# Layer 2's keys and values projected behind the first experts; the second experts write weighted rows by index, which are loaded whole at the end

## The chip, the cores and the metric

The kernel runs on one core of one Trainium2 chip. The engines are TensorE (PE in the profile; PEld is its weight load), VectorE (DVE), ScalarE (ACT), GpSimd (POOL) and SyncE (SP), which here only issues DMAs. The metric is the device time of one execution in microseconds, as the median of several runs.

## The reference

Two layers work on x, 8 × 256 tokens of 256 numbers. Each is a cross-attention over the same context, with 16 heads, and a mixture of experts, both added to x:

```python
x = x + _L0_xattn_ref(_layernorm(x), ctx, ctx, mask, ...)
x = x + _L0_ffn_ref(_layernorm(x), ...)   # 8 experts, 2 per token, LayerNorm at the end
x = x + _L1_xattn_ref(_layernorm(x), ctx, ctx, ...)
x = x + _L1_ffn_ref(_layernorm(x), ...)   # 32 experts, 4 per token, and one shared expert
```

The second mixture is the one that is rewritten. Each token chooses 4 of 32 experts, with weights that add up to 1; an expert takes at most cap = 320 choices, the later ones are dropped:

```python
dest = jnp.where(keep, fe * cap + pos, E * cap)
xe = xp[buf_tok].reshape(E, cap, DIM)
h = silu(einsum('ecd,edh->ech', xe, w1)) * einsum('ecd,edh->ech', xe, w3)
out = einsum('ech,ehd->ecd', h, w2) * buf_w.reshape(E, cap, 1)
y = jnp.zeros((N + 1, DIM)).at[buf_tok].add(out.reshape(E * cap, DIM))[:N]
z = silu(xf @ sw1) * (xf @ sw3) @ sw2
return y + z
```

## The kernel before, in words

The 2048 tokens lie in 16 tiles of 128 partitions; two tiles are a batch (B = 8 batches). The program is a row of blocks, and a block ends for all engines together: constants, the first layer's keys, values and queries, `attention` 0, `place_first`, `experts_first`, `combine_first`, `attention` 1, `experts_second`, `combine_second`. In a block every engine runs its own list of instructions in the order in which they are written, and waits on semaphores. `in_steps(engine, n, [(lag, f), ...])` writes such a list: in step s it calls each f in the order given for item s − lag.

Products that must be exact to fp32 are made from upper and lower halves: ScalarE copies a tile into the reduced type (`..._high`), VectorE or GpSimd subtracts that copy from the tile (`..._low`), and TensorE adds three products.

**Keys and values** (`KeysAndValues`): `load` fetches a batch's context (L219), `project` makes keys and values on TensorE (L241, L247), `high` copies the upper half of the keys on ScalarE (L260), `low` subtracts the lower half (L273) and copies the values (L282) on VectorE, and `store` writes 512 KB of keys (L225) and 512 KB of values (L227) to memory, where `attention` reads them. For layer 2 all this stands in `place_first`, beside GpSimd's 32 indirect writes that scatter the tokens to the first experts' slots (L1530) and SP's loads of the first experts' tables (7 MB).

**combine_first** gathers each token's two rows (GpSimd, L1753), weighs and normalises them on VectorE (L1771 to L1810) with an inverse root from GpSimd, and makes layer 2's queries (`Queries`): mean and variance of the new x on VectorE (L313, L317), their inverse root on GpSimd (L322), transposes and products on TensorE, halves on ScalarE and VectorE (L344), stores on SP (L398). VectorE's list has one step per tile, and within it first the mixture's stages and then, once in two steps, the queries'.

**experts_second** runs 32 experts of 320 slots. Per expert, SP loads three weights (w1, w3, w2, L1976) and the slots' rows (L1985, L1987); TensorE turns the rows (L2026), multiplies by w1 and w3 (`F.up`), and by w2 (`F.down`, both L1886); ScalarE makes upper halves (L1911, L2050, L2053, L1924) and silu (L1918); VectorE the lower half of the rows (L1930), the gate (L1938), its lower half (L1943) and a copy of y (L2077, L2078); GpSimd the lower halves of w1 and w3 together (L2005) and of w2 (L2008). ScalarE's queue stores y to `slots_out1`. In TensorE's list a step is: turn(s), up(s − 1), down(s − 2); an `up` waits for the weights' and rows' lower halves.

**combine_second** computes the shared expert batch by batch on the same engines, and gathers for each of the 16 tiles four rows per token on GpSimd (L2112), which VectorE weighs and adds to x (L2138). SP stores a tile when it is done (L2103).

## Time and profile before

| | before |
|---|---|
| median of the runs | 1297.8 us (1297.43 to 1299.87, 3 runs) |
| the profiled execution's own time | 1303.47 us |
| its span | 1301.7 us, 22338 instructions |
| TensorE busy | 974.9 us (75%), mean granted clock 0.859 |
| VectorE busy | 716.4 us (55%) |
| ScalarE, GpSimd busy | 449.6 us (35%), 450.2 us (35%) |
| moved by DMA | 181.09 MB, mean 139 GB/s |

The blocks follow each other in the span: constants to 22 us, first projections to 98, attention 0 to 344, placing (with keys and values) to 415, first experts to 587, first combine to 700, attention 1 to 966, second experts to 1206, last combine to 1301.7. A share of busy time over the whole span is a mean over blocks of different kinds, so each block is read by itself: which engine is busy in it, and where that engine is not, which wait ends last. A row of the timeline gives the start in us, the length in us, the engine, the line of the kernel, what is written from what, and in brackets how long the engine stood idle before and what ended that. An engine's name with q (SPq) is its queue of DMA issues.

### The profile page before, as it was taken

The numbers are of one execution on the slowest core, as the hardware profiler recorded it, in microseconds if no ns is written. First come the engines' busy times: TensorE is split into PE (matmuls) and PEld (weight loads), VectorE is DVE, ScalarE is ACT, GpSimd is POOL, SyncE is SP. The second block draws the span as 40 slices with busy tenths as digits, with TensorE's granted clock in tenths as the row PEclk, the third lists the DMA queues.
The fourth block names the chain that finished last, engine by engine and source line by source line (L and its number), as shares of the span: only waits on it lengthen the run. The fifth ranks groups of instructions, "written<-read, shape, count | busy, mean of one in ns | idle before, by whom it ended". The sixth has DMA issues, their size and how long they took to land. (4 is left out here: it accounts for less than half of the span.)

```text
span 1301.7 us, 22338 instructions
## 1 busy us (share of the span) xinstructions
PE 974.9 (75%) x6036; PEld 777.8 (60%) x6066; DVE 716.4 (55%) x2068; ACT 449.6 (35%) x912; POOL 450.2 (35%) x421
## 2 busy tenths in 40 slices
PE   3919999998465999990262998888509999998651
PEld 2816777775343666670241776666308999998551
DVE  3525666663411666655764568777614555554464
ACT  1401444444000444440020455445205555554310
POOL 1062010001270111117618003344445555553776
PEclk9965999998686999995565799899758999999885
DMA  6857878852296122212136655462137666672343
GB/s 207 291 148 156 183 164 194 199 133 78 95 378 233 55 65 64 64 45 85 57 129 89 91 94 110 97 122 76 44 103 238 217 214 209 207 225 72 93 124 117
DMA packets 132973, 181.09 MB, mean 139 GB/s; under 512 B 15216, under 2 KB 113208, under 8 KB 129840
## 3 DMA queue, kind: packets, MB, share of 16 engines
q1 hardware_dynamic: 104976, 137.35, 40.0%
q0 software_dynamic: 9216, 24.93, 6.1%
q10 hardware_dynamic: 18720, 18.10, 4.2%
q8 instruction: 27, 0.44, 0.2%
q14 instruction: 34, 0.28, 0.1%
HBM read 109.00 MB, written 71.30 MB: 139 GB/s over the span
## 5 line engine op out<-in xcount | busy, mean ns | idle before, releaser
L850 DVE TENSOR_REDUCE neg_max<-ps_s 128x2 f32<-128x512 f32 x256 | 171.6, 687 | 112.0 <-PE ps_s L686 109.9
L994 ACT ACTIVATE probs<-ps_p 128x512 f32<-128x512 f32 x256 | 150.8, 597 | 196.9 <-PE ps_p L715 193.0
L686 PE MATMUL ps_s<-k_stack,q_stack 65*128 65x256 f32 x512 | 140.5, 376 | 62.5 <-DMA q_stack<-qd 56.0
L715 PE MATMUL ps_p<-q_stack,k_stack 67*128 67x256 f32 (+1 forms) x512 | 132.6, 345 | 0.0
L686 PEld LDWEIGHTS ps_s<-k_stack,q_stack 65*128 65x128 f32 x512 | 102.6, 224 | 45.6 <-issue 29.1
L1195 POOL TENSOR_TENSOR m_rstd<-m_var,minus_half 128x2 f32<-128x2 f32 x16 | 11.4, 713 | 308.1 <-DVE m_var L1189 308.1
L2005 POOL TENSOR_TENSOR m_w_low<-m_w,m_w_high 128x1024 fp32r<-128x1024 f32 x32 | 77.2, 2412 | 107.1 <-ACT m_w_high L2050 107.1
L715 PEld LDWEIGHTS ps_p<-q_stack,k_stack 67*128 67x128 f32 (+1 forms) x512 | 105.6, 206 | 11.9
L1637 ACT ACTIVATE ht<-ps_m0ht,m_ln 128x128 f32<-128x128 f32 x160 | 60.3, 458 | 71.7 <-PE ps_m0ht L1608 71.7
L1690 POOL TENSOR_TENSOR h_rstd<-h_var,minus_half 128x1 f32<-128x1 f32 x40 | 21.7, 543 | 167.1 <-DVE h_var L1669 167.1
L1600 PE MATMUL ps_m0h<-m_w,xgt 128*128 x160 | 78.0, 611 | 0.4 <-issue 0.4
L1938 DVE TENSOR_TENSOR gated<-ps_m1b,silu 128x320 f32<-128x320 f32 (+1 forms) x80 | 37.7, 478 | 73.6 <-ACT silu L1918 73.2
L1616 PE MATMUL ps_m0y<-m_w,ht 128*128 x320 | 75.9, 380 | 0.8 <-ACT ht L1637 0.8
L241 PE MATMUL ps_k<-ctx,wk 128*128 128x256 f32 x128 | 39.0, 459 | 47.7 <-ACT wk L457 22.4
L734 PE MATMUL ps_vt<-probs,v 128*32 128x256 f32 x1024 | 73.4, 407 | 1.0 <-ACT probs L994 1.0
L2112 POOL DMA_INDIRECT z_rows<-slots_out,slot_read x64 | 65.4, 1021 | 20.9 <-issue 19.2
L1425 POOL DMA_INDIRECT slots_in<-m_xn,slot x64 | 62.9, 983 | 21.5 <-issue 21.5
L1616 PEld LDWEIGHTS ps_m0y<-m_w,ht 128*128 128x128 f32 x320 | 57.7, 190 | 7.7 <-issue 1.4
L711 PE MATMUL ps_p<-neg_max_t,one_head 128*128 128x512 f32 x128 | 61.7, 482 | 0.2 <-ACT probs L994 0.2
L2026 PE MATMUL ps_m1x<-ident,xe 128*128 128x128 f32 (+1 forms) x192 | 38.4, 290 | 30.6 <-DMA xe<-slots_in 30.6
L241 PEld LDWEIGHTS ps_k<-ctx,wk 128*128 128x128 f32 x128 | 28.5, 230 | 54.7 <-issue 36.8
L365 PE MATMUL ps_xt<-ident,xn 128*128 128x128 f32 x64 | 12.7, 334 | 61.4 <-DVE xn L330 61.4
(252 smaller groups left out, 2488.4 us busy)
## 6 DMA issues: line engine op xcount, KB each, us to landing
m_w<-in_m_w SPq DMA_DIRECT2D x96, 256.0 KB, 3.3
k_stack<-kd SPq DMA_DIRECT2D x96, 128.0 KB, 3.9
q_stack<-qd SPq DMA_DIRECT2D x96, 128.0 KB, 5.5
slots_in<-zero_row SPq DMA_DIRECT2D x8, 1280.0 KB, 8.3
kd<-k_parts SPq DMA_DIRECT2D x32, 256.0 KB, 3.6
vd<-v_ones SPq DMA_DIRECT2D x16, 512.0 KB, 4.8
qd<-q_parts SPq DMA_DIRECT2D x32, 256.0 KB, 2.5
v<-vd SPq DMA_DIRECT2D x16, 512.0 KB, 4.6
```

The lines of the kernel that those rows point to most:

```text
L241: last = nc.tensor.matmul(self.ps_k[u][:, m], c[f"wk{l}"][:, k, m * P:(m + 1) * P], ctx[:, k], start=k == 0, stop=k == KT - 1)
L686: last = nc.tensor.matmul(bank[:, qt], QS[u][0:ROW_PAD + 1, n, qt * P:(qt + 1) * P], KS[u][0:ROW_PAD + 1, n], start=not masked, stop=not m ...
L711: nc.tensor.matmul(bank[:], SEL[:, h % HH], MT[:, h // HH].unsqueeze(1).broadcast_to([P, TB, S]), start=not masked, stop=False)
L715: last = nc.tensor.matmul(bank[:, kt], KS[u][0:rows, h, kt * P:(kt + 1) * P], QS[u][0:rows, h], start=in_rows and not masked, stop=not mas ...
L734: last = nc.tensor.matmul(ps_v[j * HV:(j + 1) * HV, 0:S], V[u][:, kt, h], PT[:, h % NP, kt], start=kt == 0, stop=kt == TB - 1)
L850: nc.vector.tensor_reduce(NMAX[u][:, :, n], ps_s[n % 2][:], AX.X, ALU.max, negate=True).then_inc(reduced, 1)
L994: nc.scalar.activation(PT[:, h % NP], ps_p[h % 2][:], ACT.Exp).then_inc(probs_done, 1)
L1425: self.nc.gpsimd.indirect_dma_start(table, bass.IndirectOffsetOnAxis(ap=self.slot[u][:, k, t:t + 1], axis=0), self.xn[u][:, t], None, boun ...
L1600: last = nc.tensor.matmul(ps_h[u % 2][:], xt[u % 2][:, k], W1[:, bass.ds(e, 1), k].rearrange("p o h -> p (o h)"), start=k == 0, stop=k == ...
L1616: last = nc.tensor.matmul(ps_y[u % 2][:, 0:D], ht[u % 2][:, k], W2[:, bass.ds(e, 1), k].rearrange("p o h -> p (o h)"), start=k == 0, stop= ...
L2005: nc.gpsimd.tensor_tensor(upw[1][u % 2][:], w[u][:, 0:2], upw[0][u % 2][:].bitcast(fp32), ALU.subtract)\
L2112: nc.gpsimd.indirect_dma_start(yk[t % NB][:, k], None, c["slots_out1"], bass.IndirectOffsetOnAxis(ap=SLOT[:, k, t:t + 1], axis=0))\
```

## The change

Five things are changed. (1) Layer 2's keys and values leave `place_first` and go into `combine_first`; VectorE's `kv.low` stands between the mixture's stages and the queries' mean. (2) Each row that is scattered to a slot of the second experts takes 16 numbers more along: the token's number, its four experts and their weights. (3) In `experts_second`, VectorE works out from these each slot's weight and the row of its result (`weigh`), ScalarE copies y times that weight (`copy_y`), and GpSimd writes it by index to `expert_parts` (`add_rows`), 8192 rows by choice and token, and spare rows for empty slots. Of the weights' lower halves, w1's stays on GpSimd, those of w3 and w2 go to VectorE (`split`). (4) `expert_parts` is cleared during `attention` 1, where the shared expert's weights are loaded and split too. (5) `combine_second` is gone: the shared expert follows in `experts_second`'s block, and per batch SP loads the four parts whole (1 MB, three buffers), GpSimd adds them in pairs (L2123 of the change) and VectorE adds the pairs and x.

```diff
+                ext = self.xn[u][:, :, D:D + 1 + 2 * K]
+                nc.vector.tensor_copy(ext[:, :, 0:1], self.c["token"][:, at].unsqueeze(2))
+                nc.vector.tensor_scalar(ext[:, :, 1:1 + K], self.idxf[:].rearrange("p k t -> p t k"), 1.0, None, ALU.add)
+                nc.vector.tensor_copy(ext[:, :, 1 + K:1 + 2 * K], self.wt[:].rearrange("p k t -> p t k"))
...
-            in_steps(sp, B, [(0, on(sp, kv.load)), (0, expert), (2, on(sp, kv.store))])
-            kv.end(sp)
...
+            in_steps(sp, E0, [(0, expert)])
...
-            kv.begin_dve(dve)
-            in_steps(dve, B, [(0, on(dve, kv.low))])
...
-            for b in range(B):
-                q.store(sp, b, b % 2)
+            in_steps(sp, B, [(0, on(sp, kv.load)), (1, on(sp, kv.store)), (5, on(sp, q.store))])
...
-            in_steps(pe, B, [(0, on(pe, q.transposes)), (1, on(pe, q.project))])
+            in_steps(pe, B, [(0, on(pe, kv.project)), (2, on(pe, q.transposes)), (3, on(pe, q.project))])
...
+                b = batch_of(s - LAG_LOW_KV)
+                if b is not None:
+                    kv.low(dve, b, b % 2)
...
+    def clear_parts(self, sp, b):
+        if isinstance(b, int) and b == 0:
+            sp.wait_ge(self.zeros_set, 1)
+        rows = self.c["parts"][1:1 + K1 * N].rearrange("(b p n) d -> b p (n d)", b=B, p=P)
+        sp.dma_start(rows[bass.ds(b, 1)].rearrange("o p (n d) -> (o p) n d", n=2), self.zeros[:].unsqueeze(1).broadcast_to([P, 2, 4 * D]))\
+            .then_inc(self.parts_cleared, 16)
...
+            def load_parts(b):
+                for k in range(K1):
+                    at = 1 + k * N + b * S
+                    sp.dma_start(Z[b % NZ][:, k], c["parts"][at:at + S].rearrange("(t p) d -> p t d", p=P)).then_inc(z_loaded[b], 16)
+
+            for b in range(NZ):
+                load_parts(b)
+            out = d["out"].rearrange("(t p) d -> p t d", p=P)
+            for b in range(B):
+                sp.wait_ge(z_added, b + 1)
+                sp.dma_start(out[:, b * TB:(b + 1) * TB], X[:, b * TB:(b + 1) * TB]).then_inc(done, 16)
+                if b + NZ < B:
+                    load_parts(b + NZ)
...
                 pool.wait_ge(w_high, e * 2 + 1)
-                nc.gpsimd.tensor_tensor(upw[1][u % 2][:], w[u][:, 0:2], upw[0][u % 2][:].bitcast(fp32), ALU.subtract)\
-                    .then_inc(w_low, 1)
-                pool.wait_ge(w_high, e * 2 + 2)
-                nc.gpsimd.tensor_tensor(dnw[1][u][:], w[u][:, 2], dnw[0][u][:].bitcast(fp32), ALU.subtract).then_inc(w_low, 1)
-
-            in_steps(pool, E1, [(0, split)], NB)
-            pool.wait_ge(F.shared_high, 1)
-            nc.gpsimd.tensor_tensor(F.shared_parts[1][:], F.shared[:], F.shared_parts[0][:].bitcast(fp32), ALU.subtract)\
-                .then_inc(F.shared_low, 1)
...
+            def add_rows(e, u):
...
+                nc.gpsimd.tensor_tensor(hold[:, u:u + 1], one, one, ALU.mult).then_inc(y_freed, 1)
+                for s, (at, n) in enumerate(SLOT_TILES):
+                    nc.gpsimd.indirect_dma_start(c["parts"], bass.IndirectOffsetOnAxis(ap=row[u][0:n, s:s + 1], axis=0),
+                                                 ys[u][0:n, s], None, bounds_check=ROWS1 - 1, oob_is_err=False)\
+                        .then_inc(row_sent[u], 16)
+
+            in_steps(pool, E1, [(0, split), (3, add_rows)], NB, first=2)
+            for b in range(B):
+                pool.wait_ge(z_loaded[b], 16 * K1)
+                z = Z[b % NZ]
+                for k in (0, 2):
+                    nc.gpsimd.tensor_tensor(z[:, k], z[:, k], z[:, k + 1], ALU.add).then_inc(z_paired, 1)
 
...
+            def copy_y(e, u):
+                act.wait_ge(F.down_made, e + 1 + NB)
+                act.wait_ge(meta, (e + 1 + NB) * METAS)
+                act.wait_ge(y_freed, e + 1)
+                for s, (at, n) in enumerate(SLOT_TILES):
+                    ins = nc.scalar.activation(ys[u][0:n, s], F.ps_y[0:n, s // 2, s % 2 * D:s % 2 * D + D], ACT.Copy,
+                                               scale=share[u][0:n, s:s + 1])
+                ins.then_inc(F.y_copied, 1)
...
+            def split(e, u):
+                dve.wait_ge(w_high, e * 2 + 1)
+                nc.vector.tensor_tensor(upw[1][u % 2][:, 1], w[u][:, 1], upw[0][u % 2][:, 1].bitcast(fp32), ALU.subtract)\
+                    .then_inc(w23_low, 1)
+                dve.wait_ge(w_high, e * 2 + 2)
+                nc.vector.tensor_tensor(dnw[1][u][:], w[u][:, 2], dnw[0][u][:].bitcast(fp32), ALU.subtract).then_inc(w23_low, 1)
+
...
+            def weigh(e, u):
...
+                nc.vector.scalar_tensor_tensor(mine[:], experts, expert, weights, ALU.is_equal, ALU.mult).then_inc(meta, 1)
+                nc.vector.scalar_tensor_tensor(part[:], experts, expert, c["choice_row"][:], ALU.is_equal, ALU.mult).then_inc(meta, 1)
+                nc.vector.scalar_tensor_tensor(empty[:], token_in[:, :, 0], 0.0, c["spare"][:, u], ALU.is_equal, ALU.mult).then_inc(meta, 1)
...
+                nc.vector.tensor_reduce(share[u][:], mine[:], AX.X, ALU.add).then_inc(meta, 1)
...
+                               (0, split), (1, weigh)], NB)
...
+            def add_chosen(b):
+                dve.wait_ge(z_paired, 2 * b + 2)
+                at = slice(b * TB, (b + 1) * TB)
+                z = Z[b % NZ]
+                nc.vector.tensor_tensor(z[:, 0], z[:, 0], z[:, 2], ALU.add).then_inc(z_first, 1)
                 dve.wait_ge(F.y_copied, E1 + b + 3)
-
-            def add_chosen(t):
...
-def combine_second(p, c, F):
...
-        def _(pool):
-            for t in range(NT):
-                if t >= NB:
-                    pool.wait_ge(added, K1 * (t - NB + 1))
-                for k in range(K1):
-                    nc.gpsimd.indirect_dma_start(yk[t % NB][:, k], None, c["slots_out1"],
-                                                 bass.IndirectOffsetOnAxis(ap=SLOT[:, k, t:t + 1], axis=0))\
-                        .then_inc(gathered[t % NB], 16)
```

VectorE in the second experts, one expert of the unrolled list (xet_low is the lower half of the rows, gated_low that of the gate; ye is y; m_w_low are lower halves of weights). Before:

```order
L1930 TENSOR_TENSOR xet_low_11533<-ps_m1x,xet_high_11531 128x640
L1938 TENSOR_TENSOR gated_11536<-ps_m1b,silu_11534 128x320 x2
L1943 TENSOR_TENSOR gated_low_11540<-gated_11536,gated_high_11538 128x640
L2077 COPY ye_11563<-ps_m1y 128x512
L2078 COPY ye_11563<-ps_m1y 64x256
```

Now:

```order
L1991 TENSOR_TENSOR xet_low_11661<-ps_m1x,xet_high_11659 128x640
L1999 TENSOR_TENSOR gated_11664<-ps_m1b,silu_11662 128x320 x2
L2004 TENSOR_TENSOR gated_low_11668<-gated_11664,gated_high_11666 128x640
L2194 TENSOR_TENSOR m_w_low_11680<-m_w_11676,m_w_high_11678 128x512
L2197 TENSOR_TENSOR m_w_low_11688<-m_w_11676,m_w_high_11684 128x512
L2207 SCALAR_TENSOR_TENSOR weight_mine<-xe_11691,count 128x12
L2208 SCALAR_TENSOR_TENSOR choice_mine<-xe_11691,count,choice_row 128x12
L2209 SCALAR_TENSOR_TENSOR slot_empty<-xe_11691,spare 128x3
L2211 TENSOR_REDUCE weight_slot_11696<-weight_mine 128x3
L2213 TENSOR_REDUCE slot_offset<-choice_mine 128x3
L2215 TENSOR_TENSOR slot_token<-slot_empty,xe_11691 128x3
L2217 TENSOR_TENSOR sum_row_11705<-slot_token,slot_offset 128x3
```

The copies of y are gone from behind the lower half of the gate; in their place stand two splits of weights and the seven small steps of the slots' weights and rows.

GpSimd in the same place. Before, two experts:

```order
L2008 TENSOR_TENSOR m_w_low_11555<-m_w_11543,m_w_high_11551 128x512
L2004 ISA
L2005 TENSOR_TENSOR m_w_low_11548<-m_w_11544,m_w_high_11546 128x1024
L2007 REGISTER_ALU
L2008 TENSOR_TENSOR m_w_low_11556<-m_w_11544,m_w_high_11552 128x512
```

Now, two experts:

```order
L2100 TENSOR_TENSOR m_w_low_11680<-m_w_11674,m_w_high_11678 128x512
L2112 TENSOR_TENSOR rows_hold<-minus_half 1x1
L2114 DMA expert_parts<-ye_11709,sum_row_11705 9473x256 x3
L2100 TENSOR_TENSOR m_w_low_11679<-m_w_11675,m_w_high_11677 128x512
L2112 TENSOR_TENSOR rows_hold<-minus_half 1x1
L2114 DMA expert_parts<-ye_11710,sum_row_11706 9473x256 x3
```

Two subtractions per expert have become one of a third of the size, a step on one number and three indirect writes.

SP in the first combine (ctx is the context, kd, vd and qd are the stored keys, values and queries). Before, only the queries' stores:

```order
L398 DMA qd<-q_parts_6915 128x2x256 x2
L398 DMA qd<-q_parts_6916 128x2x256 x2
L398 DMA qd<-q_parts_6915 128x2x256 x2
L398 DMA qd<-q_parts_6916 128x2x256 x2
L398 DMA qd<-q_parts_6915 128x2x256 x2
```

Now, from the first of these stores:

```order
L229 DMA kd<-k_parts_6714 128x2x256 x2
L231 DMA vd<-v_ones_6716 128x1024
L402 DMA qd<-q_parts_6725 128x2x256 x2
L1053 UNCONDITIONAL_BRANCH
L223 DMA ctx_6712<-in_ctx 128x512
L229 DMA kd<-k_parts_6715 128x2x256 x2
L231 DMA vd<-v_ones_6717 128x1024
L402 DMA qd<-q_parts_6726 128x2x256 x2
L223 DMA ctx_6713<-in_ctx 128x512
```

The loads of the last two batches' context stand behind the first two batches' stores of queries.

## Rows read from the trace of the kernel before

**Rows 1.** Windows by stage: length, busy PE, PEld, DVE, ACT, POOL (instructions), PE clock, DMA share, GB/s.
```profile
344.00:415.00 71.00, 36.80 (x129) 29.01 (x129) 17.40 (x59) 5.38 (x17) 31.41 (x32) 0.79 0.88 313
587.00:700.00 113.00, 29.01 (x96) 21.77 (x96) 70.66 (x220) 9.83 (x24) 63.23 (x61) 0.59 0.28 83
966.00:1206.00 240.00, 222.24 (x1536) 205.80 (x1536) 114.16 (x192) 120.52 (x194) 118.92 (x67) 0.96 0.62 197
1206.00:1301.70 95.70, 44.75 (x288) 42.82 (x288) 52.86 (x104) 15.43 (x32) 68.78 (x65) 0.75 0.38 110
```

**Rows 2.** Timeline, 389 to 416: GpSimd, VectorE, SP. Start, length, engine, line, what.
```profile
389.62 0.98 POOL L1530 DMA_INDIRECT slots_in<-xn_all,slot  x1 [0.30 <-issue]
...
406.86 0.76 DVE L273 TENSOR_TENSOR k_parts<-ps_k,k_parts 128x256 fp32r<-128x256 f32 x2 [4.19 <-ACT k_parts L260]
407.53 0.75 DVE L282 COPY v_ones<-ps_v 128x256 f32<-128x256 f32 x2
408.30 0.89 SPq L225 DMA_DIRECT2D kd<-k_parts  x2
409.23 0.49 SPq L227 DMA_DIRECT2D vd<-v_ones  x1
...
413.35 2.17 SPq L1574 DMA_DIRECT2D xg<-slots_in  x4
```

**Rows 3.** Timeline, 625 to 635: GpSimd and VectorE in the first combine.
```profile
625.72 0.81 POOL L322 TENSOR_TENSOR rstd<-var,minus_half 128x2 f32<-128x2 f32 x1 [1.58 <-DVE var L317]
...
631.02 0.48 DVE L1771 SCALAR_TENSOR_TENSOR ffn<-y_rows,choice_weight,xn_all 128x256 f32<-128x256 f32 x1 [1.69 <-DMA y_rows<-slots_out,slot]
...
634.56 0.81 POOL L322 TENSOR_TENSOR rstd<-var,minus_half 128x2 f32<-128x2 f32 x1 [1.58 <-DVE var L317]
```

**Rows 4.** Timeline, 1090 to 1092: VectorE and TensorE in the second experts.
```profile
1090.01 0.82 DVE L1943 TENSOR_TENSOR gated_low<-gated,gated_high 128x640 fp32r<-128x640 f32 x1 [0.80 <-ACT gated_high L1924]
1090.75 0.68 DVE L2077 COPY ye<-ps_m1y 128x512 f32<-128x512 f32 x1
1091.18 0.42 PE L1886 MATMUL ps_m1a<-xet_high,m_w_high 128*128 128x320 f32 x1
```

**Rows 5.** One line, L2112: ns min/median/max, first and last start.
```profile
L2112 POOL DMA_INDIRECT z_rows<-slots_out,slot_read x64: 952/957/1462, 1211.1 to 1294.7; - x64
```

**Rows 6.** Timeline, 652 to 659: VectorE in the first combine.
```profile
652.81 0.75 DVE L344 TENSOR_TENSOR q_parts<-ps_q,q_parts 128x256 fp32r<-128x256 f32 x2
...
657.99 0.23 DVE L313 BATCH_NORM_AGGREGATE mean_var<-x_stats 128x2 f32<-128x6 f32 x2
```

**Rows 7.** DMA issues: KB each, median us from issue to landing.
```profile
qd<-q_parts SPq DMA_DIRECT2D x32, 256.0 KB, 2.5
...
ctx<-in_ctx SPq DMA_DIRECT2D x16, 256.0 KB, 6.0
```

**Rows 8.** Timeline, 20 to 32: TensorE, one batch's keys.
```profile
28.60 1.89 PE L241 MATMUL ps_k<-ctx,wk 128*128 128x256 f32 x8
```

**Rows 9.** Waits of TensorE, 700 to 966: us in total, times, longest.
```profile
PE ps_s L686 <- DMA q_stack<-qd: 29.2, 3, 28.3
```

**Rows 10.** One line, L1930, the shared batches' shape.
```profile
L1930 DVE TENSOR_TENSOR xet_low<-xn_turned,xet_high x8: 680/691/770, 1211.1 to 1257.8; 128x512 fp32r<-128x512 f32 x8
```

**Rows 11.** Timeline, 993 to 996 and 1217 to 1219: GpSimd and VectorE.
```profile
993.57 1.30 POOL L2008 TENSOR_TENSOR m_w_low<-m_w,m_w_high 128x512 fp32r<-128x512 f32 x1
994.33 1.22 DVE L1943 TENSOR_TENSOR gated_low<-gated,gated_high 128x640 fp32r<-128x640 f32 x1 [0.87 <-ACT gated_high L1924]
...
1217.45 0.95 POOL L2112 DMA_INDIRECT z_rows<-slots_out,slot_read  x1 [0.30 <-issue]
1217.93 0.69 DVE L1943 TENSOR_TENSOR gated_low<-gated,gated_high 128x512 fp32r<-128x512 f32 x1 [0.76 <-ACT gated_high L1924]
```

**Rows 12.** Timeline, 1202 to 1204: VectorE, the last expert's rows.
```profile
1203.04 0.41 DVE L2078 COPY ye<-ps_m1y 64x256 f32<-64x256 f32 x1
```

**Rows 13.** Timeline, 1224 to 1227: TensorE, a shared batch's start.
```profile
1225.43 0.39 PE L1886 MATMUL ps_m1a<-xet_high,m_shared_high 128*128 128x256 f32 x1 [1.24 <-DVE gated L1938]
```

More of the change, by code:

```diff
@@ L484, in first_projections, with attention @@
     kv.psum.close()
-def attention(p, c, l, R, fill):
+def attention(p, c, l, R, fill, F=None):
     nc = p.nc
@@ L592, in _ @@
             R.begin_pool(pool)
+            if F:
+                nc.gpsimd.memset(F.zeros[:], 0.0).then_inc(F.zeros_set, 1)
             def batch(b, u):
+                if F and isinstance(b, int) and b == 1:
+                    F.low_shared(pool)
                 if exists(b, -2) and l == 1:
@@ L989, in batch @@
             def batch(b, u):
+                if F and isinstance(b, int) and b == 1:
+                    F.high_shared(act)
                 for h in range(H):
@@ L1020, in attention, with in_steps @@
     psum.close()
-def in_steps(engine, n, stages, unroll=2):
+def in_steps(engine, n, stages, unroll=2, first=1):
     most = max(lag for lag, _ in stages)
-    first = (most + unroll - 1) // unroll
+    first = max(first, (most + unroll - 1) // unroll)
     last = n // unroll
@@ L1954, in experts_second @@
     start = p.top
+    Z = [p.sb(f"expert_parts{n}", [P, K1, TB, D], fp32) for n in range(NZ)]
+    past = p.top
+    p.top = start
     w = [p.sb(f"m1_w{u}", [P, 3, KT, D], fp32) for u in range(NB)]
+    p.top = max(p.top, past)
     upw = F.parts("m1_w13", [P, 2, KT, D], 2)
     dnw = F.parts("m1_w2", [P, KT, D], NB)
-    xe = [p.sb(f"xe{u}", [P, NS, D], fp32) for u in range(NB)]
+    xe = [p.sb(f"xe{u}", [P, NS, D + EXT], fp32) for u in range(NB)]
+    mine = p.sb("weight_mine", [P, NS, K1], fp32)
+    share = [p.sb(f"weight_slot{u}", [P, NS], fp32) for u in range(NB)]
+    part = p.sb("choice_mine", [P, NS, K1], fp32)
+    empty, offset, token = (p.sb("slot_" + n, [P, NS], fp32) for n in ("empty", "offset", "token"))
+    hold = p.sb("rows_hold", [1, NB], fp32)
+    row = [p.sb(f"sum_row{u}", [P, NS], int32) for u in range(NB)]
     ys = [p.sb(f"ye{u}", [P, NS, D], fp32) for u in range(NB)]
@@ L2150, in _ @@
                     F.low_gated(dve, E1 + s - 1, (s - 1) % 2, S)
-                if s >= 3:
-                    for t in range((s - 3) * TB, (s - 2) * TB):
-                        add_chosen(t)
+                if s >= 4:
+                    add_chosen(s - 4)
+    psum.close()
     F.psum.close()
@@ L2199, in program @@
         routing = Routing(p, c, 1, E1, K1)
+        shared = Gated(p, c)
         kept = p.top
-        attention(p, c, 1, routing, None)
+        attention(p, c, 1, routing, None, shared)
         p.top = kept
-        shared = Gated(p)
+        shared.open()
         experts_second(p, c, routing, shared)
-        combine_second(p, c, shared)
         p.stack.close()
```

223 lines of the change are left out of this document (130 added, 93 removed).

## Prediction

> **What bounds the kernel now.** I read the profile from the stages inward. The windows by stage come first [rows 1]: TensorE is the bound only where it is busy nearly all the time, which of the four stages that the change rewrites is so in the second experts (222 of 240 us). In the other three it is not: while the first mixture's rows are placed (71 us) the DMA share is 0.88, while they are combined (113 us) TensorE is busy 29 us and VectorE 71, and in the last combine (96 us) GpSimd is busiest, 69 us. So I looked in each for the wait that ends last.
>
> Placing: GpSimd issues its last scattered row group at 389.62, done at 390.60, but the stage goes on until SP has issued the last store of layer 2's keys and values (409.23 + 0.49), and the first load of the experts follows at 413.35 [rows 2]. The 19 us between are keys and values alone.
>
> First combine: a loop through three engines, not a busy engine. VectorE's first multiply waits 1.69 us for gathered rows, GpSimd's inversion waits 1.58 us for VectorE's variance, and the next gathers are queued behind that inversion. It comes round every 634.56 − 625.72 = 8.84 us, once per batch [rows 3].
>
> Second experts: TensorE starts an expert's first product at 1091.18 with no idle time before it. VectorE has issued the lower half of the gated rows of the expert before and begins to copy y at 1090.75 [rows 4]. The two are 0.43 us apart: anything put between them that takes longer stops TensorE.
>
> Last combine: 64 gathers on GpSimd, 0.957 us each and 0.30 to the next, from 1211.1 to 1294.7 [rows 5, 11], that is 64 × 1.26 = 81 us of the 95.7.
>
> **The change, part by part.** The sum is made against the profiled execution, 1303.5 us, which stands 5.7 above the median of the runs, 1297.8.
>
> *Placing without keys and values.* The stage then ends with the scatters. I keep the same way from the end to the next load (409.72 to 413.35, 3.6 us) though a scatter's landing may be shorter than that of the store: 409.72 − 390.60 = 19.1. I take **−19**; between −17, if the tables' loads that were queued among the keys and values hold it, and −21. They should not: 7 MB at the stage's 313 GB/s [rows 1] are 23 us, done before 380.
>
> *Keys and values in the first combine.* Their matmuls and their upper halves lie on TensorE and ScalarE, which are idle most of that stage [rows 1]. Their lower halves go to VectorE, in every second step, between the mixture's steps and the mean and variance that GpSimd waits for: inside the loop. Two subtractions and two copies take 406.86 to 407.53 and as much again [rows 2], 1.34 us; × 8 batches = 10.7 (six in the loop, two in the part after the gathers, where VectorE has no gaps). Nothing covers it, since VectorE and GpSimd wait for each other there.
> The loads add to it. On SP the context loads of batches 6 and 7 are behind the stores of the first two batches of queries, which wait for VectorE. The first of these queries is done at 652.81 + 0.75, and the lower half that needs batch 6's keys comes at 657.99 [rows 6]. Between them must fit two store issues and a load issue (1.3), the load's landing (2.5 to 6.0 [rows 7]; I take 3, as the stage's DMA share is 0.28), the keys' matmuls (1.89 [rows 8]) and the upper half (0.7, as the lower one of that size), 6.9 us in 4.4, and then the values' matmuls. That makes VectorE wait about 3.1 us, twice: 6.3 (2 to 10 by the two landings). The 1 MB that each batch now stores beside the gathers I price at 2.5 (nothing, if they share the engines without loss, to 7, if each of 8 batches delays its gathers by half a landing). Together **+19.5**, from +11 to +28.
>
> *Constants and routing.* Two index rows and three conversions more at the start, before the loads: **+0.7**. The rows of the second mixture grow from 1024 to 1088 bytes: nothing, since 6% more of a transfer of some 3 us is hidden in four buffers.
>
> *Second attention.* It gains 8 MB of zeros and the shared experts' weights. The only wait for a DMA there is the queries' at its start (28.3 us at the longest [rows 9]). What stands before that moves only if the zeros are ahead of it on SP, and they are issued after the batch's own loads. **+1**; 0 to 4.
>
> *Second experts.* Two of three weight splits move from GpSimd to VectorE, straight behind the lower half of the gated rows, and the next expert's first product waits for the first of them. A subtraction of this size out of SBUF takes 0.691 [rows 10]. So TensorE may start at 1090.75 + 0.69 and a handover of up to 0.15, that is 1091.59, where it started at 1091.18: 0.41 late, 0.28 with a handover of 0.02 (VectorE's end at 408.28, SP's issue at 408.30 [rows 2]). I take 0.36 for each of 31 experts: **+11**, from 9 to 13 by these two, 0 if the start of TensorE has room I don't see, 20 if the seven small steps of the weights (some 1.5 us at about 0.2 each; two independent ones take 0.23 [rows 6]) also push the next gate. Otherwise VectorE has room: copying y leaves it (0.68 [rows 4] and 0.41 [rows 12]), two splits and the small steps come (2.9). GpSimd gets one split of 1.30 [rows 11] and three indirect writes of about 1.26 [rows 5], 5.1 us and a small step ahead of them, in a period of 7.2. ScalarE copies y in place of issuing stores.
>
> *Last combine.* The 64 gathers and their adds go. The shared experts follow the last expert without a change of block: copies of y end at 1203.45 [rows 12], then an upper and a lower half (0.69 each [rows 10]): TensorE starts near 1204.9, before the time of the first gather, 1211.1. TensorE's busy time per shared batch is 44.75 / 8 = 5.6 at a granted clock of 0.75 [rows 1]; waits of 1.24 for the gate [rows 13] come to it, and I set them against faster matmuls in a stage that now follows a busy TensorE (0.96 in the experts). Eight batches end near 1250. The fifth batch's sum, which frees the buffer for the last batch's parts, comes near 1247; then four loads (about 5.5 with their issue), two pair sums on GpSimd (2 × 1.30 [rows 11]), two adds on VectorE (1.4) and the last store. End at 1259.5 instead of 1301.7: **−42**. Between −36 (pair sums that collide with VectorE) and −44.
>
> Sum: −19 + 19.5 + 0.7 + 1 + 11 − 42 = −28.8. Profiled execution about 1274.7, median about **1269**.
>
> **Where a rule is weighed.** In the trace, a gather that began at 1217.45 and took 0.95 did not hold up the two-input subtraction that VectorE began at 1217.93 (0.69 us, as always); a split on GpSimd from 993.57 to 994.87 did: the lower gated half took 1.22 where it took 0.82 at 1090.01 [rows 4, 11]. The Trainium skill, page "SBUF — State Buffer", section "Who interferes with whom", says that a VectorE instruction with two SBUF inputs contends with a GpSimd instruction that reads SBUF, and that the one issued first holds the port for the whole instruction. By that rule the splits now on VectorE and the indirect writes now on GpSimd would block each other; the trace agrees for GpSimd's split, and not for its gathers. By the page's rule the sum would be that of the third rival, 1298 or more; by the gather's row it is 1269.
>
> **The rivals.**
> *More cover than I see (−46, about 1252).* VectorE's and SP's waits in the combine overlap with the loop's own waits (1.58 and 1.69 us a batch [rows 3]), so keys and values cost 11, and the 0.4 us in the second experts disappear (0 to 5) if TensorE's start has room that the timeline doesn't show. For it: these waits exist. Against: the loop has no slack, so its waits move along.
> *Keys and values cost more than their place gave back (about 1283).* With the stores among the gathers the combine grows by 28, the experts by 15: −19 + 28 + 0.7 + 2 + 15 − 42 = −15. For it: the landing of a context load was 6.0 us in the loaded stage [rows 7]. Against: the share of DMA here is 0.28.
> *Slower: the indirect writes hold up VectorE.* Place: the second experts, lower gated half and first split, both two-input and both at a time when a write now runs. Price: at most the 0.96 of a write for each, 1.9 us an expert, 31 × 1.9 = 59, giving 1269 + 59 = 1328. It decides from 0.93 us an expert on (28.8 / 31), that is about one full block each: 1298. For it: the 1.22 above. Against: the gather of [rows 11]. In the forecast's own case GpSimd waits instead, and it has over 1 us an expert to spare.
>
> **How the numbers follow.** Forecast as worked out (1262 to 1277): 0.46. More cover: 0.25, from 1246 to 1262. Dearer keys and values: 0.19, from 1277 to 1297. The port against VectorE: 0.07, above 1295. The rest, 0.03, is a gain eaten whole at no place that I can name. The range of 1246 to 1290 holds the first, nearly all of the second and most of the third, 0.81 with the edges. A measurement of this kernel can tell 0.2%, 2.6 us. Faster by more: 0.46 + 0.25 + 0.17 = 0.88; within it 0.04 (the upper edge of the third case, half of the rest); slower 0.08 (the port, the other half).
>
> **What would show it.** The first load of the first experts 19 us earlier; the combine 130 to 141 us long instead of 113, with VectorE's variance in odd steps 1.3 us later and a wait for context loads before its 14th to 16th kv step; in the second experts TensorE idle 0.3 to 0.4 us before each expert's first product, put down to VectorE's weight split, and VectorE's subtractions of 0.69 unstretched; a tail after the last expert of 56 us with no GpSimd gathers. I am wrong if the period of an expert stays at that of before or passes 8 us, if the combine grows by less than 10 or over 30, or if the tail waits for the loads of the parts.

## The result and the profile after

The changed kernel takes 1283.85 us (median of 4 runs, 1280.56 to 1287.27) where the one before takes 1297.62 in the same comparison: ratio 0.9898, 95% interval 0.9861 to 0.9935. It is 13.8 us faster, where 28.8 were forecast. The time lies in the range (1246 to 1290) and has the sign of the forecast, but the gain is a little less than half of it. A second measurement of the same kernel (in the experiments, under the keys and values) gave 17.6 us. The profiled execution after took 1287.27 us, its span is 1285.2 us, 16.5 less than before.

Runs of one kernel differ by 7 us and more here, so below, stages of profiled executions are compared. How well a stage repeats is seen in the profiles of the experiments whose edit doesn't touch it: the time to the first experts' first load lies between 391.1 and 397.6 us, the first combine between 117.0 and 119.6, attention 1 between 284.5 and 290.9, the second experts between 240.0 and 243.3, and the rest to the end between 65.7 and 67.4. A difference of 2 or 3 us in one of these stages can therefore be chance. Of the kernel before there is one profile.

The stages are cut at five places of the timeline. Before, besides [rows 2] (the first row, GpSimd's first scatter, is for the placing further down):

```profile
349.74 1.20 POOL L1530 DMA_INDIRECT slots_in<-xn_all,slot  x1 [12.93 <-DVE slot L1514]
...
588.21 0.34 SPq L1730 DMA_DIRECT2D m_ln_gb<-in_m_ln_g  x1
...
685.53 0.35 SPq L642 DMA_DIRECT2D gate<-in_m_gate_w  x1
...
976.03 1.90 PE L2026 MATMUL ps_m1x<-ident,xe 128*128 128x128 f32 x6 [28.13 <-DMA xe<-slots_in]
...
1202.12 0.28 PE L1886 MATMUL ps_m1y<-m_w_high,gated_low 128*64 128x256 f32 x1
```

After, the same places (GpSimd's first and last scatter, SP's first load of each stage, TensorE's first turn; the last row is the first product of the shared expert, 2.57 us after the last product of the last expert, which so ends at 1217.76; before that was 1202.12 + 0.28):

```profile
348.74 1.23 POOL L1557 DMA_INDIRECT slots_in<-xn_all,slot  x1 [13.28 <-DVE slot L1543]
...
388.67 0.97 POOL L1557 DMA_INDIRECT slots_in<-xn_all,slot  x1 [0.30 <-issue]
394.37 25.60 SPq L1601 DMA_DIRECT2D xg<-slots_in  x12
...
568.05 0.34 SPq L1758 DMA_DIRECT2D m_ln_gb<-in_m_ln_g  x1
...
687.35 0.35 SPq L650 DMA_DIRECT2D gate<-in_m_gate_w  x1
...
977.46 1.90 PE L2136 MATMUL ps_m1x<-ident,xe 128*128 128x128 f32 x6 [28.00 <-DMA xe<-slots_in]
...
1220.33 0.55 PE L1947 MATMUL ps_m1a<-xet_high,m_shared_high 128*128 128x256 f32 x1 [2.57 <-issue]
```

| stage | before | after | difference | forecast |
|---|---|---|---|---|
| to the first experts' first load | 413.35 | 394.37 | −19.0 | −19 + 0.7 |
| first experts | 174.9 | 173.7 | −1.2 | 0 |
| first combine | 97.3 | 119.3 | +22.0 | +19.5 |
| attention 1 | 290.5 | 290.1 | −0.4 | +1 |
| second experts, first turn to last product | 226.4 | 240.3 | +13.9 | +11 |
| from there to the end | 99.3 | 67.4 | −31.9 | −42 |
| sum | 1301.7 | 1285.2 | −16.5 | −28.8 |

The windows of four of these stages after (columns as in [rows 1]):

```profile
343.50:394.40 50.90, 0.36 (x1) 0.18 (x1) 4.46 (x20) 0.22 (x1) 31.46 (x32) 0.50 0.64 227
568.00:687.30 119.30, 63.38 (x224) 49.41 (x224) 77.07 (x252) 15.10 (x40) 49.36 (x56) 0.76 0.48 161
977.50:1217.80 240.30, 224.91 (x1536) 206.35 (x1536) 146.82 (x416) 154.50 (x287) 147.11 (x155) 0.98 0.60 186
1217.80:1285.20 67.40, 38.18 (x288) 36.44 (x288) 34.30 (x56) 16.72 (x35) 26.41 (x22) 0.87 0.52 165
```

VectorE is the busiest engine of the first combine, with 77 us of 119. In the second experts TensorE is still the bound, but with 224.9 busy us in 240.3 it has stood still for 15. At the end GpSimd fell from 69 to 26 us, as intended.

Four places in detail. In the first combine the loop comes round every 627.04 − 616.15 = 10.89 us instead of 8.84 [rows 3], and VectorE waits for the keys' upper halves of batches 6 and 7, and for the last values:

```profile
616.15 0.48 DVE L1801 SCALAR_TENSOR_TENSOR ffn<-y_rows,choice_weight,xn_all 128x256 f32<-128x256 f32 x1 [2.41 <-DMA y_rows<-slots_out,slot]
...
627.04 0.48 DVE L1801 SCALAR_TENSOR_TENSOR ffn<-y_rows,choice_weight,xn_all 128x256 f32<-128x256 f32 x1 [2.41 <-DMA y_rows<-slots_out,slot]
...
651.41 0.76 DVE L277 TENSOR_TENSOR k_parts<-ps_k,k_parts 128x256 fp32r<-128x256 f32 x2 [3.27 <-ACT k_parts L264]
...
662.46 0.75 DVE L277 TENSOR_TENSOR k_parts<-ps_k,k_parts 128x256 fp32r<-128x256 f32 x2 [3.34 <-ACT k_parts L264]
...
664.55 0.76 DVE L286 COPY v_ones<-ps_v 128x256 f32<-128x256 f32 x2 [1.34 <-PE ps_v L251]
```

In the second experts, one write of GpSimd and VectorE's and TensorE's rows at one expert's start, two of TensorE's waits in this stage (us in total, times, longest), and GpSimd's split of w1, which comes once per expert:

```profile
1199.49 0.82 DVE L2004 TENSOR_TENSOR gated_low<-gated,gated_high 128x640 fp32r<-128x640 f32 x1 [0.81 <-ACT gated_high L1985]
1199.76 1.34 POOL L2114 DMA_INDIRECT expert_parts<-ye,sum_row  x1 [0.30 <-issue]
1200.23 0.68 DVE L2194 TENSOR_TENSOR m_w_low<-m_w,m_w_high 128x512 fp32r<-128x512 f32 x1
1201.04 0.41 PE L1947 MATMUL ps_m1a<-xet_high,m_w_high 128*128 128x320 f32 x1 [0.24 <-DVE m_w_low L2194]
```

```profile
PE ps_m1a L1947 <- DVE m_w_low L2194: 7.9, 28, 0.3
PE ps_m1a L1947 <- issue: 4.2, 3, 2.4
```

```profile
1181.22 1.29 POOL L2100 TENSOR_TENSOR m_w_low<-m_w,m_w_high 128x512 fp32r<-128x512 f32 x1 [1.70 <-ACT m_w_high L2164]
...
1202.79 1.29 POOL L2100 TENSOR_TENSOR m_w_low<-m_w,m_w_high 128x512 fp32r<-128x512 f32 x1 [1.69 <-ACT m_w_high L2164]
```

TensorE starts 0.24 us after the wait begins, behind the split of w3 and nothing else; 28 of 31 experts have this wait, 0.28 each. The split itself takes its 0.68, though a write of GpSimd runs beside it (from 1199.76 for 1.34 us, where the median of the writes is 1.00). The last and the fourth-last of GpSimd's splits are 21.57 us apart, 7.19 per expert, where the period was 6.83.

At the end (the fifth batch's last add, the loads it frees, the last pair sums, the last add and store; then the end of the block, which the profile calls DRAIN, in GpSimd's and SP's queues: its length in ns three times, and where it begins. It begins in the queue while the engine still works on what stands before it):

```profile
1264.74 0.69 DVE L2235 TENSOR_TENSOR x_res<-x_res,expert_parts 128x512 f32<-128x512 f32 x1
...
1265.88 2.04 SPq L2078 DMA_DIRECT2D expert_parts<-expert_parts  x4
...
1273.91 2.48 POOL L2123 TENSOR_TENSOR expert_parts<-expert_parts 128x512 f32<-128x512 f32 x2 [4.45 <-DMA expert_parts<-expert_parts]
...
1277.22 0.69 DVE L2235 TENSOR_TENSOR x_res<-x_res,expert_parts 128x512 f32<-128x512 f32 x1
1277.94 0.37 SPq L2085 DMA_DIRECT2D out_x<-x_res  x1
```

```profile
L2046 POOLq DRAIN  x1: 11095/11095/11095, 1273.9 to 1273.9; - x1
...
L2046 SPq DRAIN  x1: 7/7/7, 1280.2 to 1280.2; - x1
```

The output's last store has landed when SP reaches its end, at 1280.2. GpSimd's end begins in its queue at 1273.9 and takes 11.1 us, to 1285.0. Its last sum is done at 1276.39, so that 8.6 us remain in which nothing computes, and 4.8 of them lie behind all other engines.

### The profile page after: what moved, and what is told of

The parts are those of the page before. It is cut to its first block and busy times, and to the rows that moved or that the text cites. A ratio compares the mean times of both kernels' runs of the same rounds, so it can differ in the third digit from the quotient of the medians.

```text
span 1285.2 us, 22869 instructions
## 1 busy us (share of the span) xinstructions
PE 963.6 (75%) x6036; PEld 766.2 (60%) x6066; DVE 729.4 (57%) x2261; ACT 486.0 (38%) x1008; POOL 442.8 (34%) x472
## 5 line engine op out<-in xcount | busy, mean ns | idle before, releaser
L2114 POOL DMA_INDIRECT expert_parts<-ye,sum_row x96 | 104.8, 1092 | 25.1 <-issue 25.1
L2100 POOL TENSOR_TENSOR m_w_low<-m_w,m_w_high 128x512 fp32r<-128x512 f32 x32 | 42.2, 1318 | 74.2 <-ACT m_w_high L2164 74.2
L1687 DVE TENSOR_TENSOR hs<-ps_m0h,m_b1b 128x512 f32<-128x512 f32 x40 | 27.6, 691 | 66.0 <-PE ps_m0h L1627 62.8
L725 PE MATMUL ps_p<-neg_max_t,one_head 128*128 128x512 f32 x128 | 61.3, 479 | 0.2 <-ACT probs L1010 0.2
```

Of the source, the lines that this page charges most:

```text
L725: nc.tensor.matmul(bank[:], SEL[:, h % HH], MT[:, h // HH].unsqueeze(1).broadcast_to([P, TB, S]), start=not masked, stop=False)
L2114: nc.gpsimd.indirect_dma_start(c["parts"], bass.IndirectOffsetOnAxis(ap=row[u][0:n, s:s + 1], axis=0), ys[u][0:n, s], None, bounds_check=R ...
```

## The experiments

Each kernel is the changed one with the edit shown or named. Times are medians of 5 or 6 runs. The kernel before, run in the same comparison, lay at 1298.28 (first four kernels), 1300.71 (the next four) and 1299.02 (the last two). The changed kernel lay at 1283.85 in the comparison of the result (ratio 0.9898) and at 1280.63 in that of the first four (ratio 0.9876); these four are set against the second, and otherwise the ratios are compared. Stages are those of one profiled execution each.

**The split of w3 ahead of the gate.**

```diff
+            def split_second(e, u):
                 dve.wait_ge(w_high, e * 2 + 2)
                 nc.vector.tensor_tensor(dnw[1][u][:], w[u][:, 2], dnw[0][u][:].bitcast(fp32), ALU.subtract).then_inc(w23_low, 1)
...
-            in_steps(dve, E1, [(0, lambda e, u: F.low_x(dve, e, u % 2, ps_x[:, :, 0:CAP], CAP)),
+            in_steps(dve, E1, [(0, lambda e, u: F.low_x(dve, e, u % 2, ps_x[:, :, 0:CAP], CAP)), (0, split),
                                (1, lambda e, u: F.gate(dve, e, u % 2, CAP)), (1, lambda e, u: F.low_gated(dve, e, u % 2, CAP)),
-                               (0, split), (1, weigh)], NB)
+                               (0, split_second), (1, weigh)], NB)
```

> The changed kernel with one step of VectorE's list moved: the split of w3 stands ahead of the gate instead of behind the gate's lower half; the split of w2 stays. Theory (the split behind the lower half of the gate is what stops TensorE before each expert): TensorE's wait on the weight split (7.9 us in 28 waits) goes, the period falls from 7.18 to about 6.85 us, and the time falls by 10 to 12 us, to about 1273. Rival (the period is set by GpSimd's three indirect writes or by ScalarE's copies of y): the wait changes its name, the period stays at 7.1 to 7.2 and the time within 2 us of 1284.

Measured: 1267.02 us, ratio 0.9765 (0.9737 to 0.9793), 13.6 us less than the change. The second experts take 226.2 us, what they took before the change; TensorE's wait on the weight split is gone. The gain in the stage, 14.1 us, is more than the wait's 7.9; the three waits of "issue" (4.2) are gone too, and the only one left, of 2.6, is the start of the shared expert:

```profile
PE ps_m1a L1947 <- issue: 2.6, 1, 2.6
```

So the whole +13.9 hung on this one place in the list. GpSimd's and VectorE's splits now run at the same time:

```profile
1154.85 0.69 DVE L2194 TENSOR_TENSOR m_w_low<-m_w,m_w_high 128x512 fp32r<-128x512 f32 x1
1154.90 1.80 POOL L2100 TENSOR_TENSOR m_w_low<-m_w,m_w_high 128x512 fp32r<-128x512 f32 x1 [1.02 <-ACT m_w_high L2164]
```

VectorE's subtraction takes its 0.69, GpSimd's takes 1.80 instead of 1.29 (median of its 32: 1.79). GpSimd has the time: the stage is as short as before.

**The last pair sums on VectorE.**

```diff
-            for b in range(B):
+            for b in range(B - 1):
                 pool.wait_ge(z_loaded[b], 16 * K1)
...
             def add_chosen(b):
+                if b == B - 1:
+                    dve.wait_ge(z_loaded[b], 16 * K1)
+                    for k in (0, 2):
+                        nc.vector.tensor_tensor(Z[b % NZ][:, k], Z[b % NZ][:, k], Z[b % NZ][:, k + 1], ALU.add).then_inc(z_paired, 1)
```

> The changed kernel with the last batch's two pair sums on VectorE instead of GpSimd, all others left. Theory (GpSimd's end of the block takes some 8.6 us after its last instruction, about 0.083 us for each of the 104 indirect DMAs that it issued in this block, and so ends 5 us after the output's last store has landed): GpSimd's end comes 7 us earlier and is hidden, the time falls by 5 to 6.5 us, to about 1278. Rival (the end is set by the last store of the output): only the faster sums count, 1 to 1.3 us, so about 1283.

Measured: 1277.46 us, ratio 0.9838 (0.981 to 0.9866), 3.2 us less than the change. From the last expert to the end it takes 60.9 us, where four profiles without the edit lie between 65.7 and 67.4: 4.8 to 6.5 less. GpSimd's last sum now ends at 1268.70, its end 8.55 us later, at 1277.25, beside SP's:

```profile
L2046 POOLq DRAIN  x1: 11753/11753/11753, 1265.5 to 1265.5; - x1
...
L2046 SPq DRAIN  x1: 7/7/7, 1277.7 to 1277.7; - x1
```

**Keys and values back beside the scatters.**

> The changed kernel with layer 2's keys and values back beside the scatters of the first mixture, as before the change; all else of the change stays. Theory (the move freed 19 us there and cost 22 us behind the first experts): the time falls by 2 to 4 us, to about 1281. Rival (the move pays, as the forecast's other bound had it, since the combine would be longer for other reasons): the time rises by 5 us or more.

Measured: the kernel that ran is the changed kernel, line for line; the move back is not in it, so neither the theory nor the rival was tried. What it gives is a second measurement of the changed kernel: 1280.63 us, ratio 0.9876 (0.9846 to 0.9907), 17.6 us less than the kernel before. The 3.2 us between the two measurements of one kernel are an example of what medians of different comparisons differ by. What the move of keys and values is worth by itself can only be read from the stages: placing is 18.0 us shorter (below), the first combine 19.7 to 22.3 us longer (117.0 to 119.6 in six profiles, 97.3 before). That it gains nothing as it stands is likely, but no run shows it.

**The context loads ahead of the query stores.**

```diff
-            in_steps(sp, B, [(0, on(sp, kv.load)), (1, on(sp, kv.store)), (5, on(sp, q.store))])
+            in_steps(sp, B, [(0, on(sp, kv.load)), (2, on(sp, kv.store)), (6, on(sp, q.store))])
```

> The changed kernel with SP's list in the first combine reordered: keys and values are stored one step later and the queries one step later, so that the context loads of the last two batches are no longer behind the first two batches' query stores. Theory: VectorE's two waits of 3.3 us for the keys' upper half and 1.5 us for the values go, the combine falls from 119 to 111 or 113 us and the time by 6 to 8 us, to about 1277. Rival (these waits are the price of slow TensorE matmuls or of a busy DMA, not of the queue): they stay above 2 us each and the time within 2 us of 1284.

Measured: 1276.65 us, ratio 0.9835 (0.9805 to 0.9864), 4.0 us less than the change. The combine takes 112.6 us, where six profiles without the edit lie between 117.0 and 119.6, and of VectorE's 8.1 us of waits for keys and values 2.4 are left:

```profile
DVE k_parts L277 <- ACT k_parts L264: 2.2, 2, 1.9
DVE v_ones L286 <- PE ps_v L251: 0.2, 1, 0.2
```

Batch 6's context load now stands ahead of all query stores, batch 7's still behind the first one, but TensorE waits for neither. The 1.9 us that are left come after ScalarE has stood still 4.5 us for a store of queries, before it makes the keys' upper half.

**Four buffers for the parts.**

```diff
-    NZ = 3
+    NZ = 4
...
-    p.top = max(p.top, past)
+    p.top = p.top
```

> The changed kernel with four buffers for the parts instead of three; they lie over the experts' weights and the split weights, all read by then. Theory (at the end the last batch's load waits for the fifth batch's sum, which frees its buffer): the load is issued 5.7 us earlier, behind the fourth batch's sum, the last pair sums come some 3 to 5 us earlier, and GpSimd's end, 8.6 us behind them, with them: 3 to 6 us less, about 1279. Rival (the 8 MB are limited by the DMA engines and not by the buffer): less than 2 us.

Measured: 1278.03 us, ratio 0.9808 (0.9772 to 0.9844); from the last expert to the end 61.1 us, where without the edit it is 65.7 to 67.4. The last load had waited for a buffer. GpSimd's last sum ends at 1268.91 and the program 8.8 us later, so GpSimd's end is still what ends last.

**One indirect write per expert.**

```diff
-    ADDS = NS * 16
+    ADDS = 16
...
-                for s, (at, n) in enumerate(SLOT_TILES):
+                for s, (at, n) in enumerate(SLOT_TILES[:1]):
```

> The changed kernel with one indirect write per expert instead of three; two of three groups of 128 result rows are not written and missing from the output. Theory (GpSimd's end of a block takes 0.083 us for each indirect DMA it issued in it): with 40 instead of 104 in the last block it takes 3.3 instead of 8.6 us, GpSimd is done just before the last store has landed, and the time falls by 4.5 to 5.5 us, to about 1279. TensorE's period of 7.18 us per expert stays, as the writes do not hold up VectorE. Rival for the end (its length does not depend on their number): no change at the end. Rival for the experts (the writes do hold VectorE, or GpSimd sets the period): the period falls by 0.1 us or more, 3 us or more in all.

This kernel leaves out two of three groups of result rows; it serves for timing only. Measured: 1275.32 us, ratio 0.9802 (0.9765 to 0.9839). Its profiled span is 12.4 us shorter than that of the change. Of these, 6.1 lie behind the last expert (61.3 us instead of 67.4; 4.4 to 6.1 against all four profiles without the edit), and 5.5 in attention 1 and 2.3 in the first combine, which the edit doesn't touch and which vary by as much from run to run. The last pair of sums on GpSimd and its end:

```profile
1266.28 2.48 POOL L2123 TENSOR_TENSOR expert_parts<-expert_parts 128x512 f32<-128x512 f32 x2 [3.00 <-DMA expert_parts<-expert_parts]
```

```profile
L2046 POOLq DRAIN  x1: 5868/5868/5868, 1266.2 to 1266.2; - x1
```

The sums are done at 1268.76 and the end at 1272.07, 3.31 us later, where 8.6 had been: 0.083 us for each of 40 indirect DMAs (32 writes and 8 scatters of the routing), as for each of 104. The second experts take 240.7 us, and TensorE's waits on the split are the same 28 and 7.9 us. So these writes neither hold up VectorE nor set the period.

**Three edits together** (split ahead, last pairs on VectorE, loads ahead).

> The changed kernel with three edits together: the split of w3 ahead of the gate, the last batch's pair sums on VectorE, and the context loads ahead of the query stores. Theory (three separate places, one behind the other in time): the gains of 16.8, 6.4 and 7.2 us add up to 30 within 4, about 1254. Rival (they share a cause or uncover each other's cover): less than 24, above 1260.

Measured: 1259.0 us, ratio 0.9674 (0.9638 to 0.971). By the medians that is 24.9 less than the result's 1283.85, between the two expectations; by the ratios (0.9898 and 0.9876, less 0.9674, of 1298) 29 and 26, since this comparison's kernel before was slower. By stages it is 6.4 in the combine, 14.8 in the experts and 6.9 at the end, 28.1 together, which is what the three edits alone gave there (6.7, 14.1 and 6.5). The three places add up.

**The three edits, with four buffers and the values copied on ScalarE.** Of the edit, the new part for ScalarE:

```diff
+    def copy_values(self, act, b, u):
+        act.wait_ge(self.projected, b * 2 + 2 + 4)
+        for t in range(TB):
+            heads = self.ps_v[u][:, t].rearrange("p (h e) -> p h e", h=H)
+            ins = self.nc.scalar.activation(self.vv[u][:, t, :, 0:DH], heads, ACT.Copy)
+        ins.then_inc(self.v_emptied, 1)
```

> The three edits with four buffers for the parts, and the copies of layer 2's values moved from VectorE to ScalarE in the first combine. Theory: the copies are half of what keys and values add to VectorE in the loop, 0.67 us for each of 8 batches, 5.4; the fourth buffer lets the last sum follow the last shared batch, 4 to 5. Together 8 to 11 below the three edits, about 1244. Rival (ScalarE's copies delay its inverse halves of the queries, and the loop keeps its length): at most 5 below them.

Measured: 1255.85 us, ratio 0.9655 (0.961 to 0.9701), by the medians 3.2 us less than the three edits and not the 8 to 11 expected. The copies give what they should, 107.9 us for the combine instead of 112.9. The fourth buffer gives nothing on top of the last pairs on VectorE: 60.8 us to the end instead of 60.5. VectorE's steps of 0.69 us beside GpSimd's pair sums are longer here:

```profile
1214.62 1.12 DVE L2013 TENSOR_TENSOR gated_low<-gated,gated_high 128x512 fp32r<-128x512 f32 x1 [0.70 <-ACT gated_high L1994]
1215.56 3.01 POOL L2132 TENSOR_TENSOR expert_parts<-expert_parts 128x512 f32<-128x512 f32 x2 [0.37 <-DMA expert_parts<-expert_parts]
1215.66 1.78 DVE L2247 TENSOR_TENSOR expert_parts<-expert_parts 128x512 f32<-128x512 f32 x1
1217.55 1.58 DVE L2250 TENSOR_TENSOR x_res<-x_res,expert_parts 128x512 f32<-128x512 f32 x1
```

**Three buffers again.**

> The last kernel (three edits, values copied on ScalarE, four buffers) with three buffers again. In it VectorE's two-input steps of 0.69 us took 1.12 to 1.78 us four times beside GpSimd's pair sums. Theory (the fourth buffer only lets GpSimd's sums fall together with VectorE's steps, one engine's whole instruction waiting for the other's): the stretch from the last expert to the end stays within 1.5 us of 60.8, and the time within 3 us of 1256. Rival (the fourth buffer pays at the end): the stretch grows by 3 us or more.

Measured: 1253.46 us, ratio 0.964 (0.9612 to 0.9668); 60.4 us to the end, as the theory has it. Its reason isn't shown, since three of VectorE's steps are longer with three buffers too (1.60 to 1.77). By the median it is the fastest, about 46 us below the kernel before, but the measurements don't tell it from the kernels ahead of and behind it here (0.9655 and 0.9658).

**All pair sums on VectorE.**

> The last kernel with four buffers and all pair sums on VectorE, none on GpSimd. Theory (VectorE is held up by GpSimd's sums, each for up to 1.1 us, and has 1.1 to 1.5 us a batch to spare): no step of VectorE is longer than 0.7 us for one of this size, TensorE's waits for the gate stay at 1.1 us, and the stretch from the last expert to the end falls by 1 to 4 us, to 57 to 60. Rival (VectorE becomes the bound with 1.3 us more a batch): the shared batches take over 6 us each instead of 5.7 and the stretch grows by 2 us or more.

Measured: 1256.79 us, ratio 0.9658 (0.963 to 0.9687); 62.6 us to the end instead of 60.8. VectorE's steps are all 0.69 again, but the rival is right, just below its numbers: a shared batch takes 5.98 us instead of 5.68 (one gate's lower half starts at 1220.89, the next at 1226.88), and TensorE waits longer for the gate, 1.42 instead of 1.11:

```profile
1219.92 0.39 PE L1956 MATMUL ps_m1a<-xet_high,m_shared_high 128*128 128x256 f32 x1 [1.42 <-DVE gated L2008]
```

## Why the prediction was wrong

The mechanisms that were summed are found again; the sizes failed, and mostly one, which lacked GpSimd's end of the block altogether, in a sum where −61 and +32 leave −29, so that 10 us off in one term is a third of the result. The time is that of the second rival (about 1283), but not by its way: it had the combine at +28 and the end at −42. The two measurements of this kernel, 3.2 us apart, also say that 2.6 us can't be told here, as the prediction has it.

*Placing without keys and values (−19): about right, in part by luck.* The −19.0 of the table counts from the start of the program and holds what the stages ahead vary by. From the first scatter to the first load it is 63.61 us before (349.74 to 413.35) and 45.63 after (348.74 to 394.37; 45.5 to 45.7 in all profiles of the changed kernel and its variants), −18.0. The way from the end to the next load that I carried over, 3.6 us, was something else in the changed kernel: 4.73 us, of the scatters' landing and 2.67 of GpSimd's end of the block (below).

*Keys and values in the first combine (+19.5): right in kind, if anything a little small*, +22.0 in this profile, +19.7 to +22.3 in six. The waits I had put at 6.3 are 8.1, the loop has grown by 2.05 a round, where 1.34 for VectorE and 0.31 for contention were put. The edit of SP's order shows that the waits come from the place in the queue.

*Second attention (+1), constants (+0.7)*: they are below what can be told, so neither right nor wrong.

*Second experts (+11): right per expert, incomplete at the ends.* The period rose by 7.19 − 6.83 = 0.36, the value taken, 11 for 31 experts. The rest to 13.9 lies mostly where the list fills and empties: TensorE's three waits of "issue" are 2.40 us before the second expert's first product, 0.56 before the third's and 1.21 before the last one's. The first experiment shows that all 13.9 goes with the place of the split.

*Last combine (−42): this is the step that failed*, "End at 1259.5 instead of 1301.7". Counted from the last expert's last product:

| | forecast | measured |
|---|---|---|
| TensorE on the shared expert | +2.5 | +2.6 |
| fifth batch's sum done | +44.6 | +47.7 |
| last batch's parts there | +50.1 | +56.2 |
| last add done | +54.1 | +60.2 |
| end | +57.1 | +67.4 |

Three places are longer than the sum had them. TensorE, which stood still for 2.57 us, does its first 2.7 us on the shared expert at a granted clock of 0.50, that is 1.2 GHz, and is at 0.90 in the next three (columns as in [rows 1]; the third row is the same place before, where it had stood still for 9.54 us):

```profile
1220.30:1223.00 2.70, 2.67 (x12) 2.70 (x13) 0.53 (x1) 0.00 (x0) 2.23 (x2) 0.50 0.17 56
1223.00:1226.00 3.00, 3.00 (x25) 3.00 (x24) 0.85 (x2) 0.91 (x3) 0.91 (x1) 0.90 0.22 66
```

```profile
1211.90:1214.90 3.00, 2.97 (x14) 3.00 (x15) 0.53 (x1) 0.03 (x1) 2.12 (x3) 0.52 0.30 90
```

The first 15 products came 0.21 us apart instead of 0.12, which is 1.4 us. I had argued that a busy stage before it would keep the clock up; half a batch's products ran slow all the same, and they did in every profile here (0.50 to 0.64 in the first 2.7 us, and 0.52 in the kernel before, from whose busy time I took the 5.6 us a batch). The eight shared batches take 47.5 us on TensorE where I had 45.1, and the fifth batch's sum comes 3.1 later; 1.6 of these are not accounted for. Then the last load takes 8.5 us from that sum to the first pair sum instead of 5.5, behind the out store and four issues; 1.7 of the 3 belong to this execution, as the other profile of the same kernel has 6.8. And the end: I gave the last store and the end of the program 3 us and measured 7.2, since the end of GpSimd's list was in nobody's sum. This one is shown by two edits: with GpSimd's last sums on VectorE the stretch is 4.8 to 6.5 us shorter, and with 40 indirect DMAs instead of 104 GpSimd's end takes 3.31 us instead of 8.6. In the trace of before it could be seen:

```profile
L2098 POOLq DRAIN  x1: 20403/20403/20403, 1280.6 to 1280.6; - x1
...
L2098 SPq DRAIN  x1: 7/7/7, 1301.5 to 1301.5; - x1
```

GpSimd's end began in its queue at 1280.6 and took 20.4 us, to 1301.0, which is 5.3 us after its last gather (1294.7 + 0.96 [rows 5]), and SP's end came at 1301.5. It was hidden by half a microsecond.

*The signs.* Of those by which I would be wrong one came true: the tail waits for the loads of the parts, 4.45 us before the last pair sums.

*The rivals.* The one on the port had the wrong partner. The indirect writes don't hold up VectorE: with a third of them the period is the same, and each of the 32 splits of w3 takes 0.68 to 0.69 us, most of them beside a write. The Trainium skill's rule (page "SBUF — State Buffer", section "Who interferes with whom"), that a VectorE instruction with two inputs in SBUF contends with a GpSimd instruction that reads SBUF, holds in these runs between computing instructions: GpSimd's split is 1.80 beside VectorE's, and VectorE's steps are 1.12 to 1.78 instead of 0.69 beside GpSimd's pair sums. That it would reach to the indirect writes was my own step, and these runs don't bear it out.

What stays open: why runs of one kernel differ in attention 1 by up to 6 us, whether the slow start of the shared expert can be avoided, which was not tried, and what the move of keys and values is worth by itself.

## What to carry to other kernels

Where a long stage goes and a short one takes its place, sum up the end of each engine's list too, not only its work: what was hidden by half a microsecond becomes the last thing. In an in-order list it is not the work that counts but what stands behind it: the same subtraction cost 14 us behind the gate's lower half and nothing ahead of the gate, and two context loads cost 4 to 7 us behind a store that waits for another engine. A change of several parts should be taken apart: here one part saved 18 us in one stage and cost about 20 in another, and the small edits found on the way gave about twice what the change gave.

## What the runs showed of the hardware that was not expected

GpSimd's end of a block takes 0.083 us for each indirect DMA that it has issued in this block, counted from the end of its last work or wait. Besides the rows above (104 DMAs, 8.6 us; 40, 3.31; 64 before, 5.3 from the issue of the last), the block that places the first mixture's rows has 32 and takes 2.67, which begin some 1.7 us after the last issue:

```profile
L1495 POOLq DRAIN  x1: 2669/2669/2669, 391.3 to 391.3; - x1
```

It goes by the number of DMAs and not of rows: 32, 40 and 64 DMAs of 128 rows take 0.65 ns a row, by which the 104, of which 32 move only 64 rows, would take 7.3 us and not 8.6. Whether it is the end of the block or any wait of GpSimd that asks for it was not tried. By these numbers, splitting the same rows over more DMAs would make it longer (an estimate, not tried); giving GpSimd nothing to do at the end of the program hides it, as the run with the last sums on VectorE shows.
